# Where ScalarE rounds the next expert's weights in a fused attention and expert kernel

## The edit

The roundings of pieces 0 and 1 move from the end of step 1 into step 2, pieces 2 and 3 from the end of step 4 to a place inside step 4, both behind the copies of the low-rank product and ahead of the exponential at L2. Piece 4 moves from the end of step 6 to just behind the exponential at O0 of step 6. The number and size of the roundings, and all instructions of the other engines, stay.

```diff
-        ROUND_AT = [(), (0, 1), (), (), (2, 3), (), (4,), ()]
+        ROUND_AT = {(2, "x2b"): (0, 1), (4, "x2b"): (2, 3), (6, "O0"): (4,)}
...
+                    def round_pieces(at):
+                        if not last:
+                            for p in ROUND_AT.get((t, at), ()):
+                                round_piece(e + 1, 1 - ws, p)
+
...
                     attend("x2b")
+                    round_pieces("x2b")
...
                     attend("O0")
+                    round_pieces("O0")
...
                     attend("O1")
-                    if not last:
-                        for p in ROUND_AT[t]:
-                            round_piece(e + 1, 1 - ws, p)
```

## What the kernel has to compute

```python
xn = _layernorm(x)
x = x + attention(xn) + ffn(xn)

# attention
scores = einsum('bhtd,bhsd->bhts', q, k) * scale
y = softmax(scores + causal) @ v;  return y @ Wo + bo

# ffn: weights w of 64 gates, shared by 8 experts (flat = w[:, inv_mapping])
scalar = flat.sum(-1); soft = softmax(where(flat == 0, -1e9, flat))
def _fused_linear(x, W, qa, qb, scale, w):
    a = einsum('th,krh->tkr', x, qa); b = einsum('tkr,khr->tkh', a, qb)
    return x @ W.T + scale * einsum('tkh,tk->th', b, w)
def expert(...):                       # 8 of them
    xe = x + w @ muW.T
    return _fused_linear(silu(_fused_linear(xe, gate...)) * _fused_linear(xe, up...), down...)
y = einsum('fth,tf->th', outs, scalar) + shared_expert(hidden_states)
```

## The kernel as it stood

| | |
|---|---|
| median of 3 runs | 1399.06 us (1398.57 to 1401.02) |
| profiled execution | 1401.3 us, span 1399.6 us, mean granted TensorE clock 0.978 |
| TensorE (PE) busy | 1303.2 us, 93% |
| VectorE (DVE) busy | 953.8 us, 68% |
| GpSimd (POOL) busy | 742.2 us, 53% |
| ScalarE (ACT) busy | 698.5 us, 50%, 1187 instructions |
| weight roundings (L1258) | 40, 614 ns median: 24 of 128x512, 16 of 128x384 |

### One profiled run, no edit

How to read it: one execution, slowest core, us unless ns; L and a number is a source line. 1 busy time by engine, 2 the same in 40 slices (tenths; PEclk the granted TensorE clock), 3 DMA queues, 4 the chain that set the end, 5 groups by cost and what they waited for, 6 DMA issues and landing times.

```text
span 1399.6 us, 25366 instructions
## 1 busy us (share of the span) xinstructions
PE 1303.2 (93%) x6528; PEld 884.1 (63%) x6528; DVE 953.8 (68%) x2301; ACT 698.5 (50%) x1187; POOL 742.2 (53%) x787
## 2 busy tenths in 40 slices
PE   6996999589999999999999999999999999988996
PEld 5785777256666666666666666666666666656664
DVE  6884777556766677677667766776776667756544
ACT  4554455245555445555555555554554545545442
POOL 1433222236665655555566656565666655576663
PEclk9998999789999999999999999999999999999998
DMA  5876122223233332332233333233322333233442
GB/s 183 260 244 193 40 70 78 76 69 96 81 101 102 97 87 92 105 97 87 80 106 101 95 99 99 84 90 99 102 92 88 98 98 100 86 123 104 137 136 99
DMA packets 109482, 149.59 MB, mean 107 GB/s; under 512 B 18912, under 2 KB 56928, under 8 KB 108192
## 3 DMA queue, kind: packets, MB, share of 16 engines
q1 hardware_dynamic: 109344, 148.00, 35.0%
HBM read 109.40 MB, written 38.14 MB: 105 GB/s over the span
## 4 chain that ended last, share of the span: by engine, by line
PE 61%; DVE 4%; DMA 4%; issue 4%; ACT 3%; SPq 2%; POOL 2%; DVEq 0%; ACTq 0%; POOLq 0%
PE expert_gu L1478 8%; PE expert_gu L84 5%; PE y_ps L1554 5%; PE expert_gu L85 5%; PE expert_gu L86 5%; PE score_ps L1535 4%; PE low_ps L84 4%; PE low_ps L86 4%; PE low_ps L85 4%; PE expert_out L84 3%; PE max_ps L1520 3%; PE expert_out L86 3%; PE expert_out L85 3%; DMA piece_raw<-r_scr 3%; PE y_ps L1520 1%
## 5 line engine op out<-in xcount | busy, mean ns | idle before, releaser
L1434 POOL TENSOR_TENSOR h<-h,scalar_rep 128x512 f32<-128x512 f32 (+1 forms) x128 | 165.3, 1291 | 361.8 <-DVE h L1193 305.2
L1301 ACT ACTIVATE prob<-score_ps 128x512 f32<-128x512 f32 x256 | 152.8, 597 | 328.8 <-PE score_ps L1535 327.0
L1125 DVE CUSTOM_DVE_ANT_0 max_ps<-max_ps,causal_bf 128x384 f32<-128x384 f32 (+3 forms) x357 | 169.6, 475 | 114.6 <-PE max_ps L1520 100.6
L84 PE MATMUL expert_gu<-x_hi,expert_w 128*128 128x512 f32 x384 | 186.9, 487 | 2.8 <-issue 2.8
L1377 POOL TENSOR_TENSOR eh_lo<-h,eh_hi 128x512 fp32r<-128x512 f32 (+1 forms) x128 | 161.4, 1281 | 17.0 <-ACT eh_hi L1250 14.0
L86 PE MATMUL expert_gu<-x_hi,expert_w 128*128 128x512 f32 x384 | 151.6, 395 | 0.0
L85 PE MATMUL expert_gu<-x_lo,expert_w 128*128 128x512 f32 x384 | 151.4, 394 | 0.0
L1535 PE MATMUL score_ps<-q_stack,k_stack 99*128 99x512 bf16 (+3 forms) x512 | 124.5, 304 | 8.4 <-DMA q_stack<-row_max_t 3.6
L84 PE MATMUL expert_out<-eh_hi,expert_w 128*128 128x512 f32 x256 | 113.2, 442 | 15.7 <-DVE eh_lo L1084 15.3
L1520 PE MATMUL max_ps<-k_stack,q_stack 96*128 96x384 bf16 (+3 forms) x357 | 108.7, 305 | 14.1 <-DVE row_max L1125 12.6
L1520 PEld LDWEIGHTS max_ps<-k_stack,q_stack 96*128 96x128 bf16 x357 | 34.7, 97 | 121.3 <-DVE row_max L1125 62.0
(11 more groups left out here) (209 smaller groups left out, 3211.5 us busy)
## 6 DMA issues: line engine op xcount, KB each, us to landing
soft_rep<-sw_scr SPq DMA_DIRECT2D x128, 128.0 KB
scalar_rep<-sw_scr SPq DMA_DIRECT2D x64, 256.0 KB, 3.5
qk_scr<-qk_split SPq DMA_DIRECT2D x64, 192.0 KB, 3.1
v_scr<-v_tok SPq DMA_DIRECT2D x8, 1024.0 KB, 4.0
v_stack<-v_scr SPq DMA_DIRECT2D x32, 256.0 KB, 3.2
y_scr<-low SPq DMA_DIRECT2D x32, 256.0 KB, 2.1
q_stack<-qk_scr SPq DMA_DIRECT2D x64, 96.0 KB
k_stack<-qk_scr SPq DMA_DIRECT2D x64, 96.0 KB
```

Of the source, the lines that this page charges most:

```text
L84: nc.tensor.matmul(out, w_hi, x_hi, start=start, stop=False)
L1125: nc.vector.tensor_tensor_reduce(out=bank[:, 0:wd], in0=bank[:, 0:wd], in1=g["causal_bf"][:, TT - wd:TT], scale=1.0, scalar=NEG, op0=ALU.a ...
L1301: nc.scalar.activation(o, s_ps[:], ACT.Exp, scale=SCALE).then_inc(exped, 1)
L1434: nc.gpsimd.tensor_tensor(h[c][rows], h[c][rows], srep[rows], ALU.mult).then_inc(scaled, 1)
```

## Forecast, written ahead of the run

TensorE, busy 93% of the span, was taken to bound the expert loop. From 1399.06 us, 7 x 0.39 = 2.7 us off gives 1396.4; allowing for new VectorE waits, 1396.7 us was forecast, range 1394.8 to 1399.3.

## On the chip

The edit hardly moved the run time (-0.3%).

The changed kernel takes 1396.30 us as the median of 21 runs (1393.10 to 1398.43); the kernel before, timed again beside it, takes 1400.12 us as the median of 21 runs (1396.04 to 1403.04). The ratio is 0.997 with a 95% interval of 0.9961 to 0.998, so the gain is 3.8 us by the medians, and 2.8 to 5.5 us by the interval (1400.12 x 0.002 and x 0.0039). The profiled execution took 1394.83 us, with a span of 1393.1 us and a mean granted clock of 0.978, the same as before.

The account below looks back on a forecast made before the run.

Parts of the forecast that it names:

- its seven waits of 0.39 us: TensorE's score matmul waits for the exponential of line 1304, once per expert rounded inside the loop, 2.7 us in all.
- the idle 6.92 us of ScalarE inside step 4: Idle time behind the copies in step 4, claimed to take whole the two roundings, which took 1.05 us.
- 7 x 0.39 = 2.7 us: Sum of TensorE's waits for the line 1304 exponential; if all passes to the end, 1399.06 becomes 1396.4 us.
- 0.3 us for new waits: Part of the gain that may turn into waits for VectorE's maxima, so the forecast was 1396.7 instead of 1396.4 us.
- the roundings of steps 1 and 6: Moved into step 2 and ahead of an exponential in step 6; TensorE waited for neither, so no gain.
- The feared loss of 0.53 us a pass: Step 6's moved rounding might lack input or slack, delaying each of 7 passes: 1402.8 us; chance of slower 0.09.
- the likeliest case: Whole-kernel time within the 0.2% bound, chance 0.49; the forecast gain was 0.17%.

## Review

### Why the prediction was right

The main cause of the gain is one exponential of ScalarE. In the kernel before, two weight roundings at the end of step 4 stood ahead of the exponential at the start of step 5, and TensorE waited for it 2.7 us in all, in 7 of 7 passes. Moving those two roundings alone gave 1396.79 us against 1400.21 us, and the waits were gone. Moving the other three alone gave 1398.87 us, within the uncertainty of no change (ratio 0.9992, 0.9981 to 1.0004), and the waits stayed at 2.7 us in 7. Two more copies ahead of that exponential in the kernel before made it 1406.50 us, with the wait at 8.5 us, while two such copies behind it in the changed kernel left the time at 1396.37 us.

- That TensorE bounds the loop and that its seven waits of 0.39 us belong to the two roundings at the end of step 4: right. The seven waits are gone after the change.
- That the idle 6.92 us of ScalarE inside step 4 take the two roundings whole: right. They end 5.86 us before ScalarE's next exponential.
- That the two roundings moved into step 2 are still made before GpSimd takes those pieces: right. In the trace looked at, the two roundings in step 2 end at 715.62 us (714.47 + 1.15), and GpSimd takes the first of them at 718.36 us.
- That 7 x 0.39 = 2.7 us pass to the end, less 0.3 us for new waits, 2.4 us in all: the sum came out, its two terms did not. At the spot, TensorE gained 0.47 us in each pass (1.55 to 1.08 us between two score matmuls), more than the 0.39 us, since the wait shown behind the matmul left out a part that its weight load sees (4.1 us in 8 against 2.7 us in 7). Some 0.16 us of it went into a longer wait for a VectorE maximum later in step 5. What stays is 0.34 us a pass, or 2.4 us: summed over the 7 passes, the stretch into step 5 is 3.49 us shorter and step 5 itself 1.10 us longer. That a part would turn into waits for VectorE's maxima had been said, and it was so. But 3.49 and 1.10 us stand where 2.7 and 0.3 us were put, and that both differences are 2.4 us is luck.
- That the roundings of steps 1 and 6 give nothing: off by a little. With them alone moved, the stretches over steps 2 and 6 were 0.36 and 0.17 us shorter over 7 passes, 0.5 us in all; which wait became shorter there is not shown.
- The feared loss of 0.53 us a pass, from the rounding moved ahead of an exponential in step 6, did not come: ScalarE still idled 0.93 us between that rounding and its next exponential.
- The time: 1396.7 us was forecast and 1396.30 us measured, inside the range of 1394.8 to 1399.3 us. The gain was sized too small, 2.4 us against a measured 3.8 us (2.8 to 5.5), and the kernel before, timed over 21 runs, is at 1400.12 us and not at the 1399.06 us of the first three. The start too low by 1.1 us and the gain too small by 1.4 us nearly cancel, so that the time was met within 0.4 us is luck too. The gain fell just over the bound of 0.2%, where the likeliest case had been put just under it.

The stretches named in the traces add up to 2.9 us. The rest of the 3.8 us is not assigned: the interval holds 2.9 us, and the time outside these stretches wanders from trace to trace, in the last expert above all. In the trace of the changed kernel a single stretch there is 2.40 us shorter than before, and in that with the three other roundings moved, which did nothing for the last expert either, the same stretch is 2.02 us shorter; even in that of the slower kernel with the two more copies it is 2.01 us shorter. So this stretch was long in the one trace of the kernel before, and it is no part of the gain.

### What to carry to other kernels

An in-order engine that is half idle can still hold up the one that bounds the kernel, if independent work stands ahead of the instruction that is waited for. Look for the wait first, whose number of occurrences matches the number of bursts, then for the longest idle time of the helping engine in which the inputs are already there, and expect a gain of the wait alone, less what the next producer in line takes back: here 3.49 less 1.10 us over 7 passes. Size the wait by the distance between the starts of the matmuls around it, since the wait shown behind the matmul can leave out a part (0.39 of 0.47 us here). Moving the instructions that were not waited for brought little, 0.5 us here.

### What the runs showed of the hardware

Short operations of ScalarE can overlap at their ends, so a queue of them can cost less than the sum of its records: a rounding of 128x512 has a record of 0.626 us in the mean, but two of them are one group of 1.05 us, after which the exponential's record starts 0.95 us behind the first one's start (633.62 - 632.67); the two 128x384 copies took 0.84 us to the start of what followed, where one such rounding alone shows 0.53 us. The Trainium skill, page "ScalarE: Activation LUTs", section "What ACT_TABLE_LOAD costs", says that consecutive activations overlap by about 93 ns; here the two copies' records reach 0.10 us beyond the start of what follows (0.94 - 0.84), which agrees. Not every neighbour overlaps, though: in the kernel before, the exponential that starts at 632.04 us with a record of 0.60 us is followed by the two roundings at 632.67 us, 0.03 us after its end.

A subtraction on VectorE of 64x256, two inputs in SBUF, took 0.41 us beside an idle GpSimd and 2.30 us (before) and 2.45 us (changed) beside a busy one. Its late end, not TensorE's own work, took back a third of the gain of this change in step 5 (0.16 of 0.47 us). With the two copies behind the exponential, GpSimd's work came with a gap in it, and the same subtraction took 1.53 us; the wait of TensorE for the maximum behind it was then gone:

```profile
635.74 1.53 DVE L1108 TENSOR_TENSOR expert_w<-piece_raw,expert_w 64x256 fp32r<-64x256 f32 x1
```

```profile
635.68 1.28 POOL L1384 TENSOR_TENSOR eh_lo<-h,eh_hi 48x512 fp32r<-48x512 f32 x1 [0.46 <-ACT eh_hi L1250]
```
